# Two branches around unused tile slots, GpSimd drains, and a new order of early work in a graph layer with a routed feed-forward

## The edit

TensorE's turns of six slots, and the last two slots, each get a branch on the number of slots in use. GpSimd drains after every fourth used slot. The loads of the third and later experts wait until the first three gathers have landed. The statistics of x and the subtraction of the mean are done and signalled by pairs of tiles instead of fours; the transposes of the adjacency quarters are spread otherwise and stand at the end of a step, behind the x work. Among the early tiles the split of a weight third, `positions(3)`, `places(3)`, the slot lists and the row copies change places. The down product waits for the low part of the hidden values by halves.

```diff
--- before.py
+++ after.py
@@ -465,6 +465,8 @@
             sp.wait_ge(s_lo, 2 * S1)
             sp.wait_ge(s_mm, 2 * S1)
             sp.dma_start(info[:, :, :], slots.rearrange("(q s) v -> q s v", s=P)).then_inc(s_inf, 16)
+            for u in range(YR):
+                sp.wait_ge(s_xg[u], 16)
             with sp.Fori(2, E) as r:
                 e = expert_at(bass.ds(r, 1))
                 for n in range(3):
@@ -600,6 +602,8 @@
                 else:
                     with nc.gpsimd.If(total > j):
                         main_add(j)
+                        if j % 4 == 0:
+                            nc.gpsimd.drain()
                 if j + AHEAD < TILES:
                     gather(j + AHEAD)
             for u in range(YR):
@@ -613,10 +617,10 @@
                 act.wait_ge(s_var, n)
                 nc.scalar.activation(std[:, :], mv[:, :, 1], ACT.Sqrt).then_inc(s_sqrt, 1)
 
-            def x_sub(g):
-
-                act.wait_ge(s_mean, g + 1)
-                for i in range(CT * g, CT * (g + 1)):
+            def x_sub(g, pair):
+
+                act.wait_ge(s_mean, 2 * g + pair - 1)
+                for i in range(CT * g + 2 * pair, CT * g + 2 * pair + 2):
                     last = nc.scalar.activation(x_in[:, i, :], x_in[:, i, :], ACT.Identity, bias=minus_mean[:, i:i + 1])
                 last.then_inc(s_xn, 1)
 
@@ -734,8 +738,9 @@
                 hi_of_block(s)
                 if layer == 1 and first_expert_at(c, jb):
                     first_hi(*first_expert_at(c, jb))
-                if s < NT - CT and s % CT == 1:
-                    x_sub(1 + s // CT)
+                if s < NT - CT and s % CT in (1, 2):
+                    x_sub(1 + s // CT, s % CT - 1)
+                if s < NT - CT and s % CT == 2:
                     roots(2 + s // CT)
                 if s == CT:
                     act.wait_ge(s_const, 2)
@@ -852,12 +857,12 @@
 
             first_y(0)
             first_he_hi(1, 0)
+            third_hi(1, 1, 1)
             first_silu(2, 0)
             first_xe_hi(3)
             gap_exp(3)
             first_he_hi(1, 1)
             first_silu(2, 1)
-            third_hi(1, 1, 1)
 
             first_y(1)
             first_he_hi(2, 0)
@@ -932,25 +937,27 @@
 
             def x_norm(g, part):
 
-                tiles = slice(CT * g, CT * (g + 1))
-                if part < 2:
-                    dve.wait_ge(s_x[g], QUADS)
-                    stats_of(lambda i: x_in[:, CT * g + i, :], (2 * part, 2 * part + 1))
-                if part == 1:
-                    if g >= 1:
-                        dve.wait_ge(s_sqrt, g)
-                    for i in range(CT):
-                        last = nc.vector.bn_aggr(mv[:, i, :], stats[:, i, :])
-                    settle(last)
-                    nc.vector.tensor_scalar(minus_mean[:, tiles], mv[:, :, 0], -1.0, None, ALU.mult).then_inc(s_mean, 1)
-                    nc.vector.tensor_scalar(mv[:, :, 1], mv[:, :, 1], EPS, None, ALU.add).then_inc(s_var, 1)
-                if part == 1 and g == 0:
-                    for i in range(CT):
+                if part == 2:
+                    dve.wait_ge(s_sqrt, g + 1)
+                    nc.vector.reciprocal(x_rstd[:, CT * g:CT * (g + 1)], std[:, :]).then_inc(s_rstd, 1)
+                    return
+                pair = (2 * part, 2 * part + 1)
+                dve.wait_ge(s_x[g], QUADS)
+                stats_of(lambda i: x_in[:, CT * g + i, :], pair)
+                if g >= 1:
+                    dve.wait_ge(s_sqrt, g)
+                for i in pair:
+                    last = nc.vector.bn_aggr(mv[:, i, :], stats[:, i, :])
+                settle(last)
+                if g == 0:
+                    for i in pair:
                         last = nc.vector.tensor_scalar(x_in[:, i, :], x_in[:, i, :], mv[:, i, 0:1], None, ALU.subtract)
                     last.then_inc(s_xn, 1)
-                if part == 2:
-                    dve.wait_ge(s_sqrt, g + 1)
-                    nc.vector.reciprocal(x_rstd[:, tiles], std[:, :]).then_inc(s_rstd, 1)
+                else:
+                    nc.vector.tensor_scalar(minus_mean[:, CT * g + 2 * part:CT * g + 2 * part + 2],
+                                            mv[:, 2 * part:2 * part + 2, 0], -1.0, None, ALU.mult).then_inc(s_mean, 1)
+                if part == 1:
+                    nc.vector.tensor_scalar(mv[:, :, 1], mv[:, :, 1], EPS, None, ALU.add).then_inc(s_var, 1)
 
             def x_T_lo(t):
 
@@ -998,8 +1005,8 @@
 
             def turned_before(s):
 
-                ahead = (4, 4, 5, 6)[s] if s < CT else 5 + min(CT, max(0, s - 12))
-                return min(s + ahead, S1)
+                early = (4, 4, 6, 8, 8, 8, 10, 11, 12, 13, 14, 15)
+                return early[s] if s < len(early) else min(s + 5, S1)
 
             def turn(p):
 
@@ -1207,36 +1214,31 @@
                     lo.then_inc(s_ew, 1)
 
             dve.wait_ge(s_const, 3)
-            for part in range(3):
-                x_norm(0, part)
-                if part == 0:
-
-                    dve.wait_ge(s_w1, 16)
-                    settle(nc.vector.tensor_copy(W1s[:, 0, :, :], Wg[:, 0, :, :]))
-                    nc.vector.tensor_tensor(W1s[:, 1, :, :], Wg[:, 0, :, :], W1s[:, 0, :, :].bitcast(F32),
-                                            ALU.subtract).then_inc(s_w1s, 1)
-            turn(0)
+            x_norm(0, 0)
+            x_norm(0, 1)
+            dve.wait_ge(s_w1, 16)
+            settle(nc.vector.tensor_copy(W1s[:, 0, :, :], Wg[:, 0, :, :]))
+            nc.vector.tensor_tensor(W1s[:, 1, :, :], Wg[:, 0, :, :], W1s[:, 0, :, :].bitcast(F32),
+                                    ALU.subtract).then_inc(s_w1s, 1)
             x_T_lo(0)
-            turn(1)
+            x_norm(0, 2)
             x_T_lo(1)
-            turn(2)
-            turn(3)
+            for p in range(CT):
+                turn(p)
             z1_lo(0)
             for s in range(2 * S1):
                 layer, c, jb = s // S1, s % S1 // NT, s % NT
                 lo_of_block(s)
                 if layer == 1 and first_expert_at(c, jb):
                     first_lo(*first_expert_at(c, jb))
+                if s < NT - 2:
+                    x_T_lo(s + 2)
+                if s < NT - CT and s % CT < 3:
+                    x_norm(1 + s // CT, s % CT)
+                if s < NT - 1:
+                    z1_lo(s + 1)
                 for p in range(turned_before(s), turned_before(s + 1)):
                     turn(p)
-                if s == 0:
-                    x_norm(1, 0)
-                if s < NT - CT - 1 and (s + 1) % CT < 3:
-                    x_norm(1 + (s + 1) // CT, (s + 1) % CT)
-                if s < NT - 2:
-                    x_T_lo(s + 2)
-                if s < NT - 1:
-                    z1_lo(s + 1)
                 if s == NT - 5:
                     dve.wait_ge(s_const, 4)
                     split_bf()
@@ -1389,9 +1391,9 @@
             first_he(2, 0)
             first_xe_lo(3)
             first_he_lo(1, 1)
+            third_lo(1, 1, 1)
+            first_he(2, 1)
             places(3)
-            first_he(2, 1)
-            third_lo(1, 1, 1)
 
             first_he_lo(2, 0)
             for n in range(4):
@@ -1407,25 +1409,25 @@
             first_he_lo(3, 0)
             first_he(4, 0)
             first_xe_lo(5)
+            first_he_lo(3, 1)
+            first_he(4, 1)
             dve.wait_ge(s_selp, 1)
             nc.vector.tensor_copy(idx[:, :], sel_p).then_inc(s_slots, 1)
             nc.vector.tensor_copy(wt[:, :], wt_p)
-            first_he_lo(3, 1)
-            first_he(4, 1)
 
             first_he_lo(4, 0)
             tile_plan()
             first_he(5, 0)
             first_he_lo(4, 1)
+            row_copy(0, 0, 0)
             first_he(5, 1)
-            row_copy(0, 0, 0)
             xe_lo(0)
 
             first_he_lo(5, 0)
             hidden(0, 0)
             first_he_lo(5, 1)
+            row_copy(1, 1, 0)
             hidden(0, 1)
-            row_copy(1, 1, 0)
             xe_lo(1)
             for h in range(2):
                 he_lo(0, h)
@@ -1451,7 +1453,7 @@
 
             def x_T(t):
 
-                pe.wait_ge(s_xn, t // CT + 1)
+                pe.wait_ge(s_xn, t // 2 + 1)
                 if t >= 2:
                     pe.wait_ge(s_xtlo, t - 1)
                 for k in range(KD):
@@ -1640,9 +1642,15 @@
                     pe.wait_ge(s_he, 2 * j + 2 * EARLY - 1 + h)
                     up_half(h, buf, xeT)
 
-            def down_from(buf):
+            def down_from(buf, t):
                 o = buf * EWS + 8 * H
-                three(y_p[:, 0:D], 0, KH, heT, lambda k, lo: ew[:, o + 2 * H * lo + D * k:][:, 0:D]).then_inc(s_yp, 1)
+                for k in range(KH):
+                    if k % CT == 0:
+                        pe.wait_ge(s_helo, 2 * t + k // CT + 1)
+                    for sl, wl in ((0, 0), (0, 1), (1, 0)):
```

(38 more changed lines are left out.)

## The program it belongs to

```python
def _L0_gnn_ref(x, adj, W1, b1, W3, b3, Wf, bf):
    h = jax.nn.relu(adj @ (x @ W1) + b1)
    h = jax.nn.relu(adj @ (h @ W3) + b3)
    return jnp.tanh(h @ Wf + bf)

def _L0_ffn_ref(x, gate_w, W1, W2, W3):      # E = 8 experts, TOPK = 2
    ...
    gate_logits = xt @ gate_w
    w, idx = jax.lax.top_k(gate_logits, TOPK)
    w = jax.nn.softmax(w, axis=1).astype(xt.dtype)
    comb = jnp.zeros((T, E), dtype=xt.dtype).at[jnp.arange(T)[:, None], idx].add(w)
    out = jnp.zeros_like(xt)
    for e in range(E):
        h = jax.nn.silu(xt @ W1[e]) * (xt @ W3[e])
        out = out + h @ W2[e] * comb[:, e:e + 1]
    return out.reshape(B, S, D)
...
x = x + _L0_gnn_ref(_layernorm(x), adj, W1, b1, W3, b3, Wf, bf)      # x (2048, 256), adj (2048, 2048)
x = x + _L0_ffn_ref(_layernorm(x)[None], gate_w, EW1, EW2, EW3)[0]   # EW1, EW3 (8, 256, 1024), EW2 (8, 1024, 256)
```

## The kernel as it stood

| | us |
|---|---|
| time before, median of 3 runs (636.08 to 637.05) | 636.35 |
| the profiled execution's own time | 636.0 |
| its span in the trace | 633.9 |
| TensorE matmul busy | 581.4 (92%) |
| VectorE busy | 373.9 (59%) |
| ScalarE busy | 297.5 (47%) |
| GpSimd busy | 146.3 (23%) |

### One profiled run, no edit

The page is one execution under the profiler, slowest core; times in us unless marked ns, Lnnn a source line. Parts: engine busy times, 40 slices in busy tenths (PEclk is TensorE's granted clock), DMA queues, the critical chain, the costliest instruction groups (busy, mean ns, idle before and its releaser), DMA issues.

```text
span 633.9 us, 11133 instructions
## 1 busy us (share of the span) xinstructions
PE 581.4 (92%) x3248; PEld 494.6 (78%) x3249; DVE 373.9 (59%) x802; ACT 297.5 (47%) x561; POOL 146.3 (23%) x143
## 2 busy tenths in 40 slices
PE   2898999999999999997988999999999999999970
PEld 2676878787787868786978898898898898888860
DVE  5899888756467787567543333364335537377530
ACT  2474554566555756455422332362335436456620
POOL 3000000000002314157470322322322313313230
PEclk9899999999999999999998999999999999999995
DMA  9999990000331953321741212235112716376320
GB/s 204 223 225 212 212 196 2 0 1 0 101 100 14 247 182 100 113 63 10 208 117 18 35 19 36 34 90 158 29 20 43 214 24 188 68 224 169 79 34 9
DMA packets 66418, 63.72 MB, mean 101 GB/s; under 512 B 5914, under 2 KB 60828, under 8 KB 66364
## 3 DMA queue, kind: packets, MB, share of 16 engines
q1 hardware_dynamic: 57724, 52.32, 33.5%
q0 software_dynamic: 8224, 10.53, 9.9%
q10 hardware_dynamic: 432, 0.39, 0.2%
HBM read 54.02 MB, written 10.26 MB: 101 GB/s over the span
## 4 chain that ended last, share of the span: by engine, by line
PE 81%; DVE 7%; ACT 4%; issue 3%; DMA 1%; SPq 1%; POOL 0%; ACTq 0%; DVEq 0%; POOLq 0%
PE bank L1623 44%; PE bank L1494 8%; PE bank L1495 7%; PE bank L1496 7%; PE bank L1672 4%; PE bank L1523 2%; DVE ring L971 2%; PE bank L1507 2%; PE bank L1470 2%; PE bank L1616 1%; DMA adj_s<-in_adj 1%; DVE adj_s L1009 1%; PE bank L1520 1%; ACT ring L644 1%; ACT hTf L656 1%
## 5 line engine op out<-in xcount | busy, mean ns | idle before, releaser
L1623 PE MATMUL bank<-ew,xeT 128*128 128x512 f32 x840 | 202.2, 395 | 3.4 <-DVE ew L1331 2.9
L1623 PEld LDWEIGHTS bank<-ew,xeT 128*128 128x128 f32 x840 | 154.7, 188 | 35.0 <-issue 2.3
L1623 PE MATMUL bank<-ew,heT 128*128 128x256 f32 x840 | 110.5, 289 | 4.7 <-issue 2.4
L1494 PE MATMUL bank<-ring,Z 128*128 128x512 f32 x256 | 104.9, 410 | 6.0 <-DVE ring L971 5.6
L1623 PEld LDWEIGHTS bank<-ew,heT 128*128 128x128 f32 x840 | 104.5, 194 | 6.3 <-issue 6.1
L971 DVE TENSOR_TENSOR ring<-adj_s,ring 128x512 fp32r<-128x512 f32 x128 | 86.3, 684 | 38.5 <-ACT ring L644 35.1
L1495 PE MATMUL bank<-ring,Z 128*128 128x512 f32 x256 | 100.9, 394 | 0.0
L1496 PE MATMUL bank<-ring,Z 128*128 128x512 f32 x256 | 100.7, 393 | 0.0
L644 ACT CAST ring<-adj_s 128x512 fp32r<-128x512 f32 x128 | 76.8, 624 | 34.0 <-PE bank L1496 33.9
L553 POOL DMA_INDIRECT out<-y_st,idx_st x29 | 45.4, 1564 | 189.9 <-ACT y_st L801 168.7
L520 POOL DMA_INDIRECT slot_rows<-val,route x32 | 35.1, 1097 | 203.6 <-issue 202.1
(11 more groups left out here) (189 smaller groups left out, 557.9 us busy)
## 6 DMA issues: line engine op xcount, KB each, us to landing
w_raw<-in_L_ffn_W SPq DMA_DIRECT2D x24, 1024.0 KB
adj_s<-in_adj SPq DMA_DIRECT2D x64, 256.0 KB, 7.2
x_in<-in_x SPq DMA_DIRECT2D x16, 128.0 KB, 5.8
x_res<-in_x SPq DMA_DIRECT2D x4, 512.0 KB, 3.5
out<-x SPq DMA_DIRECT2D x4, 512.0 KB
ffn_in_rows<-x_res SPq DMA_DIRECT2D x4, 512.0 KB
xg<-ffn_in_rows,idx POOLq DMA_INDIRECT x39
Wg<-in_L_gnn_W SPq DMA_DIRECT2D x2, 256.0 KB, 3.3
```

The costliest lines, as they stand in the source:

```text
L1494: nc.tensor.matmul(a, zh, hi, start=(jb == 0), stop=False)
L1623: last = nc.tensor.matmul(out_ap, stat[:, sl, k, :], w_at(k, wl), start=(k == k0 and sl == wl == 0), stop=(k == k1 - 1 and sl == 1))
```

## Expected

TensorE was taken to bound nearly the whole span (92% busy), so time could shrink only where it stands still. Terms: 8.5 + 1.3 + 3 + 6 = 18.8, less 0.5, so about 618 us, 80% range 612 to 626.

## Timing with the edit

New time over old: 0.9721, so faster.

The changed kernel takes 618.45 us (median of 4 runs, 617.84 to 620.14) against 636.38 us before; the ratio is 0.9721, with a 95% interval of 0.970 to 0.9742. Its profiled execution has a span of 616.0 us where that of before has 633.9.

The account below looks back on a forecast made before the run.

Parts of the forecast that it names:

- the two largest places: Behind TensorE's last product, minus 8 to 9 us, and among the early tiles, minus 6 us.
- The tail: After the last product: two branches replace all but one or two of TensorE's nine unused slots, minus 8 to 9 us.
- The drains: GpSimd's drains in the loop, with the extra register load, sit beside busy products and cost at most 0.5 us.
- The x stage: At the start, x work goes before VectorE's second adjacency quarter: minus 3 us with an earlier first product.
- The clock that was to rise sooner: At the start, a clock rising sooner was to add a little to the gain; no separate size given.
- The early tiles: Reordering removes TensorE's waits for m_bf (1.7 us), ew (1.5) and about 3 of 3.8 for xs: minus 6 us.
- the later slot lists: Among the early tiles, the slot list coming later takes a little of the gain back; no separate size given.
- The last tile: The down product waited 2.32 us for both halves of heT; waiting by halves starts it some 1.3 us sooner.
- Holding back the weight loads of the later experts: Weight loads held back by some 10 us are not needed until long after; no cost was booked.

## Review

### Why the prediction was right in its sum, and where its steps missed

Forecast were 618 us in a range of 612 to 626, and 618.45 us were measured. The direction, the size and the two largest places were right: between the two profiles 9.3 of the 17.9 us came behind the last product and 5.8 from the new order among the early tiles. The largest part has a cause that the prediction did not see, and several steps missed; that the sum came out within a microsecond is luck.

**The tail: 8 to 9 us were forecast, 9.3 came, but it took two edits.** The prediction took the time behind the last scatter-add as TensorE's walk through unused slots, and held that the end would follow the last scatter once the walk was gone. The walk is real, 2.1 us for each of eight unused slots behind the last product (of ten unused in all, not nine), and TensorE reached its close only at 633.7 us. Hidden beneath it, GpSimd drained for 7.63 us at its close, until 629.3. With the branches alone added to the kernel before, the time fell by only 3.1 us and the span from 633.9 to 629.8, right to the end of that drain. With the branches kept and the drains in GpSimd's loop taken out of the changed kernel, the time rose by 5.9 us; with the drains kept and the branches taken out it rose by 11.3. From the last product to the end it is 17.9 us with neither, 13.4 to 13.5 with the branches alone, 19.6 with the drains alone and 8.5 with both. So the main cause of the measured gain is the pair: the branches end TensorE's walk, and with the drains in the loop, most of them in time in which GpSimd waits for rows, only one of 4.55 us beside and behind the last scatter-add and 0.05 us at the close are left at the end. The end is the later of the two engines, so the single effects don't add up. The branches, which the forecast credited with 8 to 9 us, gave 3.1 by themselves; the size of this term came right because an edit booked as a cost did the rest.

**The drains: "at most half a microsecond" of cost was forecast.** That step failed outright, with the sign reversed: they give 5.9 us. They were taken as work added in the loop, and the same engine's drain at its close was no term of the sum; it stands in the trace of the kernel before, as a DRAIN of 7631 ns that starts at 621.7 us. The Trainium skill, "VectorE: DVE Perf Modes", section The DRAIN you can't avoid, describes the DRAINs from the start and the end of a program, on all five engines, as boilerplate of about 12 ns each. By that rule there would have been nothing to win here. The trace of the kernel before agrees for ScalarE and TensorE (8 ns each) and SyncE (13 ns), not for VectorE (71 ns) and above all not for GpSimd (7631 ns without drains in the loop, 53 ns with them); the measurement decides.

**The x stage: 3 us were forecast, 0.2 or nothing came.** The forecast was that doing the next x work before the transposes of the second adjacency quarter removes a stop of TensorE of 2.81 us and lets the first product start earlier. The stop did go away (a shorter one of 1.46 us, for VectorE's part of an adjacency block, came before the third product), and the fifth product (product 4) started 3.4 us sooner (27.13 against 30.54). Two steps failed. The first product did not start earlier (15.59 against 15.63 us): TensorE got its first x data sooner (a wait of 7.1 us instead of 9.7), and then stood 2.08 us for VectorE's part of the first adjacency block. And the lead did not last. By product 15 it was 0.1 us (59.85 against 59.93), and with the old x stage put back the time was the same, 618.64. The clock that was to rise sooner did so in this profile (1.00 instead of 0.86 over 14 to 24 us), but was 0.83 in the profile without the branches, which has the new x stage too. The new order put the transposes of the adjacency at the end of a step for all steps, though only the first few needed it. VectorE then came to x work that ScalarE had not prepared yet, with transposes that could run queued behind it. Timeline of VectorE in the changed kernel, steps 7 and 8:

```profile
36.01 0.42 DVE L965 TENSOR_TENSOR xTs<-bank,xTs 128x256 fp32r<-128x256 f32 x1 [0.39 <-ACT xTs L632]
36.83 0.48 DVE L971 SCALAR_TENSOR_TENSOR Z<-bank,x_rstd,Z 128x256 fp32r<-128x256 f32 x1 [0.39 <-ACT Z L638]
37.23 0.70 DVE L1016 STREAM_TRANSPOSE adj_s<-adj_s 128x512 f32<-128x512 f32 x1
...
38.67 0.69 DVE L978 TENSOR_TENSOR ring<-adj_s,ring 128x512 fp32r<-128x512 f32 x1 [0.74 <-ACT ring L648]
```

and in the kernel before, where the transpose fills the same time:

```profile
35.62 0.71 DVE L1009 STREAM_TRANSPOSE adj_s<-adj_s 128x512 f32<-128x512 f32 x1
36.25 0.39 DVE L958 TENSOR_TENSOR xTs<-bank,xTs 128x256 fp32r<-128x256 f32 x1
36.58 0.48 DVE L964 SCALAR_TENSOR_TENSOR Z<-bank,x_rstd,Z 128x256 fp32r<-128x256 f32 x1
37.09 0.69 DVE L971 TENSOR_TENSOR ring<-adj_s,ring 128x512 fp32r<-128x512 f32 x1
```

From 24 to 60 us VectorE waited 0.5 us for ScalarE before and 4.2 us after. With the transposes back in front of the x work from step 4 on, and nothing else changed, it waited 1.5 us and the kernel took 615.35 us, 3.1 less. There the lead over the kernel before was 2.4 us at product 4 and 2.3 at product 15. That shows the cause of the lost lead; 2.2 of the 3.1 us lie in this stage.

**The early tiles: 6 us were forecast, 6.1 us measured.** With the old order put back the time rose by 6.1 us, and the stage from its first product to its last down product took 77.5 us instead of 71.8. The terms were TensorE's waits for m_bf (the routing masks, 1.7 us), for ew (a split third of the expert weights, 1.5) and for xs (the copied rows, about 3), less a little for the later slot lists. The old order in the changed kernel cost 1.5 us more on ew and 2.6 on xs, as forecast in kind and near in size. The wait for m_bf was 0.4 there and in the kernel before with the branches alone, so 1.7 was a value of one profile. And the slot lists took nothing back: TensorE waited 1.5 and 1.3 us for them in these two, and 1.0 in the new order. The four make 5.0 of the 5.7 us. The profiles of before and after differ by another 1.5 us there, by one down product of 4.60 us that stood in a stretch with a granted clock of 0.89 (330 to 345 us); the old order in the changed kernel showed 1.00 in that stretch and a product of 3.11 us, so the order didn't bring it.

**The last tile: 1.3 us were forecast** for the wait by halves, and the traces show 1.2: the down product waited 2.32 us in both profiles without it and 1.15 in all with it. No run took this part alone.

**Holding back the weight loads of the later experts** did no harm visible in TensorE's waits, as forecast; it was not tried by itself.

So the sum came right by luck. Forecast were 18.3 us, and 17.9 lie between the two profiles. The x stage was put 2.9 us too high. Against that stand 0.8 us more in the tail, 0.5 that were set aside for the drains, and 1.5 from one slow product that happened to fall into the profile of before; the last tile and the early tiles were off by 0.3 together. And the second half of the tail came through instructions that were written down as a cost.

### What to carry to other kernels

Where a program ends well behind its last work, list when each engine reaches its close, and how long its closing DRAIN takes: the end is a maximum, and removing the latest engine pays only down to the next (4.4 us of the tail's 9.3 here). On an engine that idles in its loop, as GpSimd did, a drain in the loop can be cheaper than the draining at the end. When a wait is moved out of an engine's way, check what the moved instructions were filling in the other steps: move them only in the steps that had the wait.

### What the runs showed of the hardware that was not expected

- GpSimd's closing DRAIN after its indirect DMAs took 7631 ns in all three profiles without drains in the loop (the kernel before, that with the branches alone, and the changed one with the drains taken out), and 53 ns in the five with six of them. In the changed kernel the six took 4.3 to 8.6 us each, the first the longest; five lay beside other engines' work. What an indirect DMA leaves to drain was not isolated.
- On TensorE's queue a compare-and-branch in the walk took 0.20 to 0.22 us in the median and the load of a plan from memory 0.30; an unused slot with three of the one and one of the other took 2.1 us.
- Skipping is not free either. In the changed kernel the branch that skips the last two slots took 3.82 us by itself, from 609.4 us nearly to TensorE's close at 613.3. It took 3.4 to 3.5 us in the four variants of the changed kernel that keep it (without the drains, with the old x stage, with the old early order, with the transposes in front), and 0.34 us in the kernel before with the branches alone. The profile shows one more transfer of instructions than before on one of the two instruction queues in those five (21 against 20), and none with the branches alone (20). The Trainium skill, "Runtime: NRT & Kernel Launch", section Instruction fetch mechanics, says that a taken branch to a page that is not loaded waits for its fetch. The extra transfer agrees with it, but no run isolates these microseconds. They did not hold the end here, since GpSimd reached its close 2.2 us later.

That branch in the changed kernel:

```profile
L1800 PEldq COMPARE_BRANCH  x1: 3820/3820/3820, 609.4 to 609.4; - x1
```
